# A transformer block's q/k/v projections: bias by matmul, column copies from PSUM, steps two chunks apart

## What was changed

- TensorE: the values get their bias from one more matmul (64 rows of ones) in each of the 32 value banks; the bias tile that VectorE added is gone. The turn-over of chunk c+1 comes right after the first bank of chunk c.
- The rest of a chunk follows two steps behind its statistics: VectorE makes the low parts of chunk c+1 after the first bank and the first values of chunk c, not after all of them.
- The copy by columns of the high part is read by ScalarE out of the PSUM bank right behind `high` (24 copies); that of the low part is made by VectorE (24 copies). ScalarE's 48 copies one chunk later are gone.
- Rows are normalized by ScalarE in all three stages. In c1qkv the values are taken out by ScalarE, in the others by VectorE.
- The split inputs live in xt, and the copies by columns in y, which held the split inputs before.
- The third group's position terms go into `high` and `low`, over the first groups' queries and keys, and wait for those to be stored, not for the first group's terms to be stored. The attention's first tiles are laid out to suit.

```diff
-def front(nc, name, src, eps, stats, parts, ident, vt, w, scratch, kept, spare=None, load=None, back=None, hidden=None):
+def front(nc, name, src, eps, stats, parts, ident, vt, w, scratch, kept, by_x=None, spare=None, load=None, back=None, hidden=None):
...
     SET = TC if back else 2 * TC
-    by_act = load is None
...
+        high, low = m.sb("high", GROUPS * T, F16), m.sb("low", GROUPS * T, F16)
         if rel:
             sent = m.sb("sent", 4 * T, F16)
-            rhi, rlo = ([[sent[:, (2 * i + k) * T:(2 * i + k + 1) * T], t[:, k * T:(k + 1) * T]] for k in range(2)]
-                        for i, t in enumerate(spare))
+            rhi, rlo = ([[u[:, k * T:(k + 1) * T] for u in (sent[:, 2 * i * T:2 * (i + 1) * T], t, full[:, :])]
+                         for k in range(2)] for i, (t, full) in enumerate(zip(spare, (high, low))))
...
-        raw_c, ch, cl = m.sb("rawc", 2 * C, parts=64), m.sb("ch", 2 * C, F16, parts=64), m.sb("cl", 2 * C, F16, parts=64)
+        raw_c, ch, cl = m.sb("rawc", W, parts=64), m.sb("ch", W, F16, parts=64), m.sb("cl", W, F16, parts=64)
...
-        bv = m.sb("bv", C)
...
-        by_x = parts
...
                     if n >= 3:
                         pe.wait_ge(s_lo, n - 2)
+                        if rel:
+                            pe.wait_ge(s_byh, n - 2)
...
-                    pe.matmul(bank, xb[:, tokens], bl[:, 2 * C:W], start=False, stop=True).then_inc(s_v, 1)
+                    pe.matmul(bank, xb[:, tokens], bl[:, 2 * C:W], start=False, stop=False)
+                    pe.matmul(bank, ones[:, 0:P], cl[:, 2 * C:W], start=False, stop=True).then_inc(s_v, 1)
 
                 if load:
                     pe.wait_ge(s_ident, 16)
-                for c in range(CHUNKS + 1):
-                    if c == 1:
+                for step in range(1, CHUNKS + 2):
+                    c = step - 2
+                    if c == 0:
                         pe.wait_ge(s_wl, 3)
                         pe.wait_ge(s_wh, 4)
                         pe.wait_ge(s_zero, 2)
-                    if c:
-                        for g in range(2):
-                            turned(c - 1, g)
-                            values(TC * (c - 1) + g)
-                    if c < CHUNKS:
-                        turn_over(c)
-                    if c:
-                        turned(c - 1, 2)
-                        for j in range(2, TC):
-                            values(TC * (c - 1) + j)
+                    if c >= 0:
+                        turned(c, 0)
+                    if step <= CHUNKS:
+                        turn_over(step - 1)
+                    if c >= 0:
+                        values(TC * c)
+                        for g in range(1, GROUPS):
+                            turned(c, g)
+                            values(TC * c + g)
+                        values(TC * c + GROUPS)
...
                         if k and g == 0:
-                            pe.wait_ge(s_byx, 2 * CHUNKS * GROUPS)
+                            pe.wait_ge(s_byh, CHUNKS * GROUPS)
+                            pe.wait_ge(s_byl, CHUNKS * GROUPS)
...
-                    if by_act:
-                        return
-                    dve.wait_ge(s_rstd, 5 * (TC * c // SET + sets + 1))
-                    if c >= 2:
-                        dve.wait_ge(s_turned, c - 1)
-                    for j in range(TC):
-                        t = TC * c + j
-                        dve.tensor_scalar(nrm[c % 2][:, j * C:(j + 1) * C], src[:, ts(t, C)], mean[:, t:t + 1],
-                                          rstd[:, t:t + 1], ALU.subtract, ALU.mult).then_inc(s_norm, 1)
...
+                def low_of(c, g):
+                    n, cols = c * GROUPS + g, at(c, g)
+                    dve.wait_ge(s_hi, n + 1)
+                    if rel:
+                        dve.wait_ge(s_byh, n + 1)
+                    dve.scalar_tensor_tensor(out=low[:, cols], in0=qp[n % 3][:, :], scalar=1.0 / W_SCALE,
+                                             in1=high[:, cols], op0=ALU.mult, op1=ALU.subtract).then_inc(s_lo, 1)
+
+                def take(t):
+                    if back:
+                        return
+                    dve.wait_ge(s_v, t + 1)
+                    dve.tensor_scalar(values_to(t), values_from(t), 1.0 / W_SCALE, None, ALU.mult).then_inc(s_vt, 1)
+
+                def exchange(c, g):
+                    if not rel:
+                        return
+                    dve.wait_ge(s_lo, c * GROUPS + g + 1)
+                    dve.tensor_copy(by_columns(by_x[g][GW:P, :], c), by_rows(low, c, g)).then_inc(s_byl, 1)
 
...
 
                 if hidden:
                     spread(0, TILES, mean0, 0)
                     settle(0, TILES, mean0, rstd0, 0)
                     dve.wait_ge(s_rstd, 5)
...
-                for c in range(CHUNKS + 1):
-                    if c:
-                        take(c - 1)
-                    if c < CHUNKS:
-                        low_parts(c)
-                    if c + 1 < CHUNKS:
-                        prepare(c + 1)
-                        finish(c + 1)
+                if back:
+                    scale_queries()
+                for step in range(CHUNKS + 2):
+                    c = step - 2
+                    if step < CHUNKS:
+                        prepare(step)
+                    if c >= 0:
+                        low_of(c, 0)
+                    if step < CHUNKS:
+                        finish(step)
+                    if c >= 0:
+                        take(TC * c)
+                    if 1 <= step <= CHUNKS:
+                        low_parts(step - 1)
+                    if c >= 0:
+                        exchange(c, 0)
+                        for g in range(1, GROUPS):
+                            low_of(c, g)
+                            take(TC * c + g)
+                            exchange(c, g)
+                        take(TC * c + GROUPS)
+                    if step == 0 and not back:
+                        scale_queries()
+                    if step == 1:
+                        split_low()
...
-                        u, k, qq = n // 16 % 2, n // 8 % 2, n % 8
+                        u, k, qq = n // 16, n // 8 % 2, n % 8
...
-
-                def by_column(c):
-
...
-                    for g in range(GROUPS):
-                        for rows, buf in ((slice(0, GW), high), (slice(GW, P), low)):
-                            act.activation(by_columns(by_x[g][rows, :], c), by_rows(buf, c, g),
-                                           ACT.Identity).then_inc(s_byx, 1)
+                    if rel:
+                        act.activation(by_columns(by_x[g][0:GW, :], c), exchanged(qp[n % 3][0:GW, :]), ACT.Identity,
+                                       scale=1.0 / W_SCALE).then_inc(s_byh, 1)
+
...
+
+                def take(t):
+                    if not back:
+                        return
+                    act.wait_ge(s_v, t + 1)
+                    act.activation(values_to(t), values_from(t), ACT.Identity, scale=1.0 / W_SCALE).then_inc(s_vt, 1)
 
                 if hidden:
                     root(0, TILES, 0)
...
-                for c in range(CHUNKS + 1):
-                    if c:
-                        for g in range(2):
-                            high_of(c - 1, g)
-                    if c < CHUNKS:
-                        high_parts(c)
-                    if c:
-                        high_of(c - 1, 2)
-                    if rel and c > 1:
-                        by_column(c - 2)
-                    if c + 1 < CHUNKS:
-                        normalize(c + 1)
+                if back:
+                    split_high()
+                for step in range(CHUNKS + 2):
+                    c = step - 2
+                    if c >= 0:
+                        high_of(c, 0)
+                        take(TC * c)
+                    if 1 <= step <= CHUNKS:
+                        high_parts(step - 1)
+                    if step < CHUNKS and TC * step % SET == 0:
+                        root(TC * step, SET, TC * step // SET + sets)
+                    if c >= 0:
+                        high_of(c, 1)
+                        take(TC * c + 1)
+                        high_of(c, 2)
+                    if step < CHUNKS:
+                        normalize(step)
+                    if c >= 0:
+                        for j in range(2, TC):
+                            take(TC * c + j)
+                    if step == 0 and not back:
+                        split_high()
...
-                by_column(CHUNKS - 1)
...
-                            act.wait_ge(kept["rel"][k][0], 256 * (past + 1))
+                            act.wait_ge(kept["qk"][k], 256 * (past + 1))
                         for qq in range(8):
                             n = g * 16 + 8 * k + qq
                             act.wait_ge(s_rel, n + 1)
-                            out_of, out, _ = rel_views(rp[n % 8], rhi[k][g % 2], rhi[k][g % 2], k, qq)
```

(73 more changed lines are left out.)

## The program it belongs to

```python
# x: (4, 32, 32, 192), 12 heads of 16; every product below is kept near float32 accuracy
x = x + conv0(_ln_c(x))          # attention with row and column position terms
t = t + ffn0(_ln_t(t))           # top 2 of 8 experts
x = x + conv1(_ln_c(x))          # the same attention, other weights
t = t + ffn1(_ln_t(t))           # layer norm, attention without position terms, MLP, top 2 of 4 experts

def conv(x):
    qkv = x @ qkv_w.T + qkv_b
    q, k, v = ...                                     # (b, 12, 1024, 16) each
    rel_h = einsum('bnhwc,hkc->bnhwk', q5, R_h)       # position terms of the row
    rel_w = einsum('bnhwc,wkc->bnhwk', q5, R_w)       # position terms of the column
    attn = softmax(q @ k.T * scale + rel_h + rel_w)
    return (attn @ v) @ proj_w.T + proj_b
```

## The kernel as it stood

| what | value |
|---|---|
| three runs | 3266.5, 3267.11, 3270.53 us |
| profiled execution | 3268.62 us, span 3266.5 us |
| TensorE / VectorE / ScalarE / GpSimd busy | 81% / 73% / 59% / 14% |
| c0qkv, 110 to 120 us, 120 to 130, 130 to 140: TensorE busy | 8.04, 2.71, 10.00 us |
| c1qkv, granted clock of the ten-us slices from 1130 to 1240 us | 0.67 to 0.99 |
| c1qkv, 1240 to 1250 us: TensorE, ScalarE busy | 1.91, 9.81 us |
| DMA share, 1260 to 1300 us | 0.89 to 0.95 |
| first maximum product of c0att, of c1att | 185.8 us, 1308.6 us |
| f1qkv, 1930 to 2030 us: TensorE busy, granted clock | 72.17 of 100 us, 0.76 |

### One profiled run, no edit

The page is one execution under the profiler, slowest core; times in us unless marked ns, Lnnn a source line. Parts: engine busy times, 40 slices in busy tenths (PEclk is TensorE's granted clock), DMA queues, the critical chain, the costliest instruction groups (busy, mean ns, idle before and its releaser), DMA issues. The chain is left out here.

```text
span 3266.5 us, 62245 instructions
## 1 busy us (share of the span) xinstructions
PE 2633.6 (81%) x18588; PEld 1197.2 (37%) x18588; DVE 2399.4 (73%) x4681; ACT 1937.5 (59%) x2701; POOL 455.1 (14%) x542
## 2 busy tenths in 40 slices
PE   5648999997499575599999956488888859599998
PEld 2502222225499434122222233011111336266666
DVE  5578999984665565799999654799999644565565
ACT  5716777773255476277777733177777734564654
POOL 0010111111333440101111101101112100000000
PEclk9859999997599877699999977599999979699999
DMA  2475776663122236656766512112222100200000
GB/s 84 155 152 105 150 149 142 144 143 119 55 76 78 74 101 187 117 124 147 149 146 145 109 39 58 34 52 58 64 60 63 47 22 1 73 6 5 10 9 11
DMA packets 209761, 282.39 MB, mean 86 GB/s; under 512 B 57934, under 2 KB 101886, under 8 KB 209610
## 3 DMA queue, kind: packets, MB, share of 16 engines
q1 hardware_dynamic: 166250, 213.15, 28.7%
q0 software_dynamic: 23696, 34.77, 4.5%
q10 hardware_dynamic: 19664, 32.60, 3.3%
HBM read 201.94 MB, written 77.46 MB: 86 GB/s over the span
## 5 line engine op out<-in xcount | busy, mean ns | idle before, releaser
L988 DVE TENSOR_REDUCE c0att_mx<-c0att_m 128x1 f32<-128x512 f32 x768 | 493.3, 685 | 35.0 <-PE c0att_m L925 29.3
L988 DVE TENSOR_REDUCE c1att_mx<-c1att_m 128x1 f32<-128x512 f32 x768 | 493.3, 685 | 34.8 <-PE c1att_m L925 29.6
L988 DVE TENSOR_REDUCE f1att_mx<-f1att_m 128x1 f32<-128x512 f32 x768 | 480.1, 682 | 21.3 <-PE f1att_m L925 19.3
L1263 ACT ACTIVATE c0att_p<-c0att_s 128x1024 f32<-128x1024 f32 x384 | 373.9, 1020 | 151.7 <-PE c0att_s L941 151.6
L1263 ACT ACTIVATE c1att_p<-c1att_s 128x1024 f32<-128x1024 f32 x384 | 373.9, 1020 | 150.9 <-PE c1att_s L941 150.7
L1263 ACT ACTIVATE f1att_p<-f1att_s 128x1024 f32<-128x1024 f32 x384 | 373.3, 1020 | 121.3 <-PE f1att_s L941 121.3
L925 PE MATMUL f1att_m<-f1att_km,f1att_qm 48*128 48x512 f16 x768 | 156.3, 403 | 130.9 <-DVE f1att_mx L988 99.4
L1694 ACT ACTIVATE moe_h<-moe_u,moe_bu 128x512 f32<-128x512 f32 x192 | 136.7, 712 | 177.0 <-PE moe_u L1611 95.1
L925 PE MATMUL c0att_m<-c0att_km,c0att_qm 64*128 64x512 f16 x768 | 156.4, 403 | 64.6 <-DVE c0att_mx L988 36.2
L925 PE MATMUL c1att_m<-c1att_km,c1att_qm 64*128 64x512 f16 x768 | 156.3, 403 | 62.8 <-DVE c1att_mx L988 35.0
L954 PE MATMUL c1att_o<-c1att_p,c1att_vs 128*32 128x512 f32 x1536 | 206.1, 609 | 0.6 <-ACT c1att_p L1263 0.6
(11 more groups left out here) (623 smaller groups left out, 5326.3 us busy)
## 6 DMA issues: line engine op xcount, KB each, us to landing
xt<-rel_parts SPq DMA_DIRECT2D x256, 128.0 KB, 5.0
xt<-qk_parts SPq DMA_DIRECT2D x192, 128.0 KB, 4.4
y<-rel_parts SPq DMA_DIRECT2D x128, 128.0 KB, 5.8
y<-qk_parts SPq DMA_DIRECT2D x96, 128.0 KB, 5.3
c0att_qm<-rel_parts SPq DMA_DIRECT2D x144, 64.0 KB, 2.1
c1att_qm<-rel_parts SPq DMA_DIRECT2D x144, 64.0 KB, 2.1
f1att_ka<-qk_parts SPq DMA_DIRECT2D x144, 64.0 KB, 2.1
expert_rows<-y SPq DMA_DIRECT2D x39, 192.0 KB, 2.0
```

Source lines behind the costliest of these rows:

```text
L988: dve.tensor_reduce(mx[:, n:n + 1], bank[:, :], AX.X, ALU.max).then_inc(s_mx, 1)
L1263: act.activation(pr[h][kt % 2][:, :], sps[h][:, :], ACT.Exp).then_inc(s_e, 1)
```

## Forecast, written ahead of the run

The prediction took the three projection stages' chunks to be bound by a chain between engines, afterwards by the busiest engine. Gains of 22 + 25 + 25 = 72 us off 3267 us gave 3196 us, between 3168 and 3228.

## Timing with the edit

The kernel now needs 2.7% less time.

Four runs of the changed kernel took 3174.89 to 3183.16 us, median 3180.16 us; beside them the kernel before had a median of 3266.81 us (3263.46 to 3270.53). The ratio is 0.9733 (95% interval 0.9716 to 0.975): 2.7% faster. The prediction was 3196 us, between 3168 and 3228.

What follows compares the result with a forecast made beforehand.

Steps and rivals of the forecast that it cites:

- the first stage: Projection stage c0qkv: 8.7 us a chunk in place of 10.5, 14 us in eight, and about 8 us at the end.
- a chain between engines: Projection stages, some 350 us of 3267 us: chunks bound by engines waiting on one another, not by one engine.
- its busiest engine: Projection stages after the change: next inputs ready during multiplication, so a chunk costs only the engine with most work.
- ScalarE's copies by columns from PSUM: Half the copies stay on ScalarE, at about 0.6 us each; ScalarE falls to some 6 to 7.5 us a chunk.
- VectorE's copies: VectorE gets three copies by columns, unseen so far, put at 0.6 us each.
- the third stage: Projection stage f1qkv: chunks 13.7 us apart, with 49.6 us of waits for low parts; gains 25 us.
- its chunk of 10.5 us: Third projection stage, f1qkv: a chunk takes 10.5 us after the change, down from 13.7 us, gaining 25 us.
- The tail: End of the first projection stage: about 8 us gained where TensorE waited for the last copies.
- the second stage: Projection stage c1qkv: VectorE binds, chunk 11.5 us where it took 13.6, so 17 us; 25 us with its end.
- the tail of the second stage: End of c1qkv: the 8.9 us wait ahead of column terms goes, less 1 us for stores filling the DMA queues.
- the third group's buffers: They free ScalarE from a wait, but the stores bind there, so nothing is counted.
- The way to slower: TensorE granted half speed throughout: chunks of 13 us cost the first stage 20 us, nothing elsewhere, 3280 us; slower 0.02.

## Looking back

### Why the prediction was right, and which terms it missed

The kernel went from 3266.81 to 3180.16 us (ratio 0.9733), forecast 3196 (its 72 us off 3267 make 3195). The mechanism was right, but the forecast gain was some 15 us short: 5 us too little in the first stage and 5 too much in the second cancelled, which was luck, and 15 were missing in the third. The main cause is the order of steps: VectorE makes the low parts of the next chunk behind the first bank of the present one, so that TensorE finds its next operands ready. With the three loops put back in the old order and all other parts of the change kept, the kernel took 3273.34 us, 10.6 us more than before the change. With only VectorE's low parts moved behind the chunk's last bank, it took 3244.05 us.

- Right: that the projection chunks were bound by a chain between engines, and that a chunk would then cost its busiest engine. TensorE's wait for VectorE ahead of a chunk's first bank summed to 19.1 us in the first stage before and to 0.8 us after, and TensorE was busy 59.24 of 60 us there after. The Trainium skill says that ScalarE's and VectorE's queues are strictly first in, first out (PSUM — Partial Sum Buffer, Engine vs sequencer instructions). The runs agree: moving six copies on ScalarE from ahead of the normalization to the end of the chunk changed the kernel from 3267.41 to 3212.29 us with the same instructions.
- Right in size: ScalarE's copies by columns from PSUM, put at 0.6 us, took 0.578 us; VectorE's copies, put at 0.6 us, took 0.614 us.
- Mis-sized, the third stage: 25 us was forecast for it and 40.1 us measured. The term that failed is its chunk of 10.5 us. That stage has no copies by columns, and the first matmuls of its first and last bank lay 66.3 us apart after (105.6 before), (1943.8 - 1877.5)/7.7 = 8.6 us a chunk (8 chunks of three banks; from the first to the last bank are 7.7 of them). The 10.5 us had no row behind them: for this stage the forecast took a little off the 13.7 us of before instead of adding up the busiest engine's chunk. TensorE was that engine, busy 58.28 of 60 us at a granted clock of 0.98. The forecast also took 49.6 us as the waits for low parts in that stage. That view counts matmuls and weight loads both: the matmuls waited 26.2 us, 8 times, and the weight loads 23.3 us of the same time.
- Mis-sized, the first stage: 22 us forecast, 27.2 measured. From the first to the last bank it gained 19.9 us where 14 was forecast, since before the change the chunks averaged 85.2/7.7 = 11.1 us and not the 10.49 us of the two that the forecast read. A chunk took 65.3/7.7 = 8.5 us after, forecast 8.7. The tail, from the last bank to the attention's first product, gave 7.0 us where 8 was forecast.
- Mis-sized, the second stage: 25 us forecast, 20.3 measured. Its chunks did better than forecast (10.3 us, not 11.5; 24.7 us gained, not 17). VectorE was the busiest engine there, as forecast, but not without gaps: 67.93 of 75 us from 1115 to 1190 us, at a granted clock of 0.91, some 9.3 of the 10.3 us of a chunk. But the first bank started 33.8 us behind the load of weights, where it was 24.9: the low parts of the weights now stand behind the additions of chunk 1, which waited for gathered rows, and TensorE waited 11.6 us for them. The waits of the second stage after:

```profile
DVE x L500 <- DMA c1qkv_sent<-expert_rows,give: 12.6, 4, 5.8
...
PE c1qkv_qp L383 <- DVE c1qkv_cl L565: 11.6, 1, 11.6
```

  The prediction had no term for the start of a stage. With the three loops in the old order, where that split comes ahead of chunk 1's additions, the start took 24.8 us again with all else of the change kept. No run moved the split forward in the new order.
- Mis-sized too, the tail of the second stage: 8 us forecast, 4.5 measured. The wait for the last copies went as forecast: from the last bank to the first column term it took 17.3 us before and 9.0 after. But from the first column term to the attention's first product it went from 58.6 to 62.4 us (58.5 both times in the first stage), with the DMA share at 0.88 to 0.94 from 1210 to 1250 us after. Why it grew in this stage alone is open. The first column terms, before and after:

```profile
L435 PE MATMUL c1qkv_qp<-y,c1qkv_th x36: 219/219/314, 1250.0 to 1277.3; 128*128 128x128 f16 x36
...
L444 PE MATMUL c1qkv_qp<-y,c1qkv_th x36: 219/219/230, 1200.7 to 1229.0; 128*128 128x128 f16 x36
```

- Right: that the third group's buffers count for nothing. With the first group's buffers used twice as before, the kernel took 3182.88 us.
- The way to slower, TensorE at half its clock throughout, did not come true: the granted clock was 1.00, 0.91 and 0.98 in the three stages' windows. Nor was the clock what was gained, or only a small part of it: the kernel before, with eight idle matmuls put ahead of the first bank of each chunk but the first, had a clock of 0.98 in place of 0.85 in the first stage and took 3266.06 us.

ScalarE's relief without the order is worth nothing (it is in the kernel of the old order, 3273.34 us, where the copies that VectorE took over stand ahead of its low parts). On top of the order it is worth about 32 us: with the 48 copies back on ScalarE, last in each chunk, the kernel took 3212.29 us. The price of the bias by matmul, and who best takes out values and normalizes rows, was not tried by itself.

### What to carry to other kernels

When each engine is busy only some 70% of a stage, look in the timeline for the one instruction that the next chunk's first matmul waits for, and move it ahead in its engine's order, behind the first result of the present chunk; here two lines of one loop were worth 64 us. Spare an engine work only with that order in place, and mind where in its queue the rest stands: the same six copies cost 55 us more ahead of the rows that TensorE needed next. When a loop is given more steps of distance, check what its start now stands behind.

### What the runs showed of the hardware that was not expected

- The same exchange of rows and columns cost ScalarE 1124 to 1127 ns from fp16 in SBUF and 578 ns from fp32 in PSUM; VectorE did it in 614 ns from fp16 in SBUF. The Trainium skill says that SBUF accesses pay once each goes to a new line of 16 bytes, which 8 values of 16 bits fill (SBUF — State Buffer, Door 1: The DMA port swizzle). ScalarE's rows fit that, since this view steps by 32 bytes and an unstrided 128x512 from PSUM took 595 ns. Whether VectorE's 614 ns hold such a share is open, as no trace here has an unstrided copy of that form on VectorE.
- A granted clock that rises need not shorten anything: from 0.85 to 0.98 in the first stage of the kernel before, with 1.4 us to show for it.
